# Two normalisations, a state-space scan, a mixture of experts and a projection, rewritten within one kernel of two layers

### What does this kernel compute?

```python
xn = _layernorm(x)                       # (8, 512, 256)
x = x + _L0_attn_ref(xn, ...) + _L0_ffn_ref(xn, ...)
xn = _layernorm(x)
x = x + _L1_attn_ref(xn, ...) + _L1_ffn_ref(xn, ...)

# _L0_attn_ref: in_proj 256 -> 1552, causal convolution of 4 taps, silu, then ssd forward and backward
Lmat = segsum_exp(A)     # out[i, j] = exp(sum_{k=j+1..i} A[k]) for i >= j, else 0; chunks of 128, 8 heads
Y_diag = jnp.einsum('bcln,bcsn,bhcls,bcshp->bclhp', C, B, Lmat, x)
# ... states carried over the chunks, gate, rms norm, out_proj 512 -> 256

# _L0_ffn_ref
h1 = jnp.maximum(jnp.einsum('th,ehf->etf', xt, W1) + b1[:, None, :], 0.0)   # 256 -> 1024
ye = jnp.einsum('etf,efh->eth', h1, W2) + b2[:, None, :]                    # 1024 -> 256
y = jnp.einsum('te,eth->th', onehot, ye) * gate[:, None]

# _L1_attn_ref
q = x @ Wq
latent_kv = (x @ Wk + x @ Wv) @ W_down_kv
k_rec, v_rec = latent_kv @ W_up_k, latent_kv @ W_up_v
```

### Which lines change?

- `normalise` keeps all 8 batches resident, writes its rows straight to their resident place, and software-pipelines the batches over the engines; the router's product is made turned (`width` x 512) and turned back. In layer 1 the turned rows stay resident (`xT_all`) too.
- `time_steps` turns the decays, takes their exponential and writes them to DRAM; `mamba` fetches them as rows broadcast to all partitions and makes the decay matrix as a scan over the decays on VectorE.
- `one_expert_each` makes the hidden rows turned, with 128 hidden units on the partitions, so that no turn follows; bias and relu are one instruction a piece, half on ScalarE and half on VectorE. The weights of the first product are fetched for each tile by the queue of SyncE; those of the second stay resident.
- `project` reads the resident `xT`; the decay table, the output weights, and the first queries, keys and values of attention are prepared or loaded in `project` and not at the head of `attend_and_experts`.

```diff
 # normalise
-    G = 2
-    TURNS = BATCH // G
+    NR = 4
-        x = s.sb("x", [P, G, CPB, D])
-        xn = s.sb("xn", [P, G, CPB, D])
-        xT = s.sb("xT", [P, G, KD, SEQ])
+        x = s.sb("x", [P, BATCH, CPB, D])
+        xT = xT_all if merge else s.sb("xT", [P, NR, KD, SEQ])
...
-                        sp.dma_start(xn_all[:, bass.ds((i * G + g) * CPB, CPB), :], xn[:, g]).then_inc(xn_kept[g], 16)
...
+                for n in range(BATCH + 3):
+                    if n < BATCH:
+                        moments(n)
+                    if 1 <= n <= BATCH:
+                        rows_out(n - 1)
+                    if n >= 3:
+                        keep(n - 3)
...
-                                mm = nc.tensor.matmul(psL[g][:, t], xT[:, g, k, t * P:(t + 1) * P], w[:, k],
-                                                      start=(k == 0), stop=(k == KD - 1))
+                        mm = nc.tensor.matmul(psL[b % 2][0:width, :], w[:, k], xT[:, at, k], start=(k == 0), stop=(k == KD - 1))
...
 # time_steps
+                nc.scalar.activation(aT[:, :, 1:P - 1], psA[:, :, 1:P - 1], ACT.Exp).then_inc(aT_ready, 1)
...
 # mamba
+                    sp.dma_start(am[:, v % NA, 1:1 + NH * P],
+                                 a_rows_d[row:row + NH, :].rearrange("h t -> (h t)").unsqueeze(0).to_broadcast([P, NH * P])
+                                 ).then_inc(am_in[v % NA], 16)
...
-                        for hf in range(2):
-                            nc.tensor.matmul(psS[hf][:], tri[1 - d][:], am[:, u % NA, 4 * hf:4 * hf + 4],
-                                             start=True, stop=True).then_inc(seg_ready, 1)
...
-                            nc.scalar.activation(L[:, u % 2, 4 * hf:4 * hf + 4], psS[hf][:], ACT.Exp).then_inc(seg_exped, 1)
...
-                        nc.gpsimd.tensor_tensor(am[:, u % NA], tri[d][:].unsqueeze(1).to_broadcast([P, NH, P]),
-                                                ab[:, d, t].unsqueeze(2).to_broadcast([P, NH, P]), ALU.mult).then_inc(am_ready, 1)
...
+                        v.tensor_tensor_scan(L[:, u % NL].rearrange("p h t -> p (h t)")[:, ::back],
+                                             am[:, u % NA, at:at + NH * P][:, ::back],
+                                             begin[:, d].rearrange("p h t -> p (h t)")[:, ::back], 0.0,
+                                             ALU.mult, ALU.add).then_inc(decayed, 1)
...
-                        v.tensor_tensor(L[:, u % 2], L[:, u % 2], Gm[:, d].unsqueeze(1).to_broadcast([P, NH, P]), ALU.mult).then_inc(L_ready, 1)
+                        v.tensor_tensor(L[:, u % NL], L[:, u % NL], gT[t % 2][:, d].unsqueeze(1).to_broadcast([P, NH, P]), ALU.mult).then_inc(L_ready, 1)
...
 # one_expert_each
-        w1 = s.sb("w1", [P, NE * W1N])
+        w1 = s.sb("w1", [P, NW, KD, DFF])
...
+                        at = sp.value_load(tile_expert[0:1, j:j + 1], min_val=0, max_val=NE - 1)
+                        sp.dma_start(w1[:, j % NW], w1_d[bass.ds(at, 1)].rearrange("o (k p) n -> p (o k) n", p=P)).then_inc(w1_in[j % NW], 16)
...
-                            mm = nc.tensor.matmul(psH[2 * b + hf][:], xT[:, b, k],
-                                                  w1[:, bass.ds(at * W1N + (k * DFF + hf * HALF), HALF)],
-                                                  start=(k == 0), stop=(k == KD - 1))
+                        for q in range(HALF):
+                            for k in range(KD):
+                                mm = nc.tensor.matmul(psH[j % 2][hf][:, q],
+                                                      w1[:, j % NW, k, (hf * HALF + q) * P:(hf * HALF + q + 1) * P], xT[:, j % 2, k],
+                                                      start=(k == 0), stop=(k == KD - 1))
...
-                            mm = nc.tensor.transpose(psT[hf][:, q], h[:, b, hf * HALF + q * P:hf * HALF + (q + 1) * P], C.ident[:])
...
+                turn_x(0)
+                for j in range(N + 1):
+                    if j < N:
+                        up(j)
+                    if j + 1 < N:
+                        turn_x(j + 1)
+                    if j:
+                        down(j - 1)
...
 # project
-                    sp.dma_start(xT[:, b % 2], xT_d[:, b * SEQ:(b + 1) * SEQ].rearrange("(k p) t -> p k t", p=P)).then_inc(xT_in[b % 2], 16)
...
+                    if b == BATCH // 2:
+
+                        for j in range(2):
+                            sp.wait_ge(stored[j][0], 16)
+                        sp.wait_ge(v_stored[0], 16)
+                        first.load_group(sp, 0)
+                        first.load_values(sp, 0)
+                for of in range(1, first.SLOTS):
+                    first.load_group(sp, of)
```

More of the change, by code:

```diff
@@ L180, in _ @@
             def _(sp):
+                sp.dma_start(x[:, 0], rows(x_d, 0)).then_inc(x_in[0], 16)
                 sp.dma_start(w[:], w_d.rearrange("(k p) n -> p k n", p=P)).then_inc(w_in, 16)
[L182 to L194, removed]
-                        sp.dma_start(xn_all[:, bass.ds((i * G + g) * CPB, CPB), :], xn[:, g]).then_inc(xn_kept[g], 16)
[L196 to L201, removed]
@@ L208, in _ @@
+                if merge:
+                    sp.wait_ge(x_kept, BATCH * 16)
+                    sp.wait_ge(xn_kept, BATCH * 16)
+                else:
+                    for j in range(NR):
+                        sp.wait_ge(xT_kept[j], BATCH // NR * 16)
             @block.vector
             def _(dve):
[L210 to L223, removed]
-                        for t in range(CPB):
[L225 to L252, removed]
@@ new lines, in _, with moments @@
+                v = nc.vector
+                c = Chain(dve, chain)
+                def moments(b):
+                    q = b % 2
+                    dve.wait_ge(x_in[b], 16)
+                    if merge:
+                        dve.wait_ge(gathered[b], CPB * 16)
+                        for t in range(CPB):
+                            at = b * CPB + t
+                            v.scalar_tensor_tensor(out=x[:, b, t], in0=got[:, b, t], scalar=merge[3][:, at:at + 1], in1=x[:, b, t],
+                                                   op0=ALU.mult, op1=ALU.add).then_inc(merged, 1)
+                        dve.wait_ge(merged, (b + 1) * CPB)
+                    for t in range(CPB):
+                        c.link(v.bn_stats(stats[:, q, t], x[:, b, t]))
+                    c.wait()
+                    even, odd = stats[:, q, :, 1], stats[:, q, :, 4]
+                    c.link(v.tensor_tensor(mean[:, b], even, odd, ALU.add))
+                    c.link(v.tensor_tensor(diff[:, q], even, odd, ALU.subtract))
+                    c.link(v.scalar_tensor_tensor(out=spread[:, q], in0=stats[:, q, :, 2], scalar=D * EPS, in1=stats[:, q, :, 5],
+                                                  op0=ALU.add, op1=ALU.add))
+                    c.wait()
+                    c.link(v.tensor_scalar(mean[:, b], mean[:, b], 0.5, None, ALU.mult))
+                    c.link(v.scalar_tensor_tensor(out=diff[:, q], in0=diff[:, q], scalar=0.25, in1=diff[:, q], op0=ALU.mult, op1=ALU.mult))
+                    c.wait()
+                    v.scalar_tensor_tensor(out=var[:, b], in0=spread[:, q], scalar=1.0 / D, in1=diff[:, q],
+                                           op0=ALU.mult, op1=ALU.add).then_inc(var_ready, 1)
@@ new lines, in rows_out, with keep @@
+                def rows_out(b):
+                    dve.wait_ge(rstd_ready, b + 1)
+                    for t in range(CPB):
+                        v.tensor_scalar(xn_all[:, b * CPB + t, :], x[:, b, t], mean[:, b, t:t + 1], rstd[:, b, t:t + 1],
+                                        ALU.subtract, ALU.mult).then_inc(xn_ready, 1)
+                def keep(b):
+                    dve.wait_ge(turned_back, b + 1)
+                    v.tensor_copy(logits[:, b * CPB:(b + 1) * CPB, :], psB[b % 2][:]).then_inc(logits_kept, 1)
@@ L266, in gather @@
                             in_offset=bass.IndirectOffsetOnAxis(ap=merge[1][:, at:at + 1], axis=0),
[L267 to L286, removed]
-                            roots(i, g)
+                            bounds_check=merge[2] - 1, oob_is_err=True).then_inc(gathered[b], 16)
@@ L289, in _, with root @@
+                def root(b):
+                    pool.wait_ge(var_ready, b + 1)
+                    nc.gpsimd.tensor_tensor(rstd[:, b], var[:, b], C.half[:, 0:CPB], ALU.pow).then_inc(rstd_ready, 1)
+                AHEAD = 2
+                for n in range(BATCH + AHEAD):
+                    if merge and n < BATCH:
+                        gather(n)
+                    if n >= AHEAD:
+                        root(n - AHEAD)
             @block.tensor
             def _(pe):
-                pe.wait_ge(w_in, 16)
@@ new lines, in products, with turn_back @@
+                def products(b):
+                    pe.wait_ge(xT_ready, (b + 1) * KD)
+                    if b >= 2:
+                        pe.wait_ge(lT_ready, b - 1)
```

(192 more changed lines are left out.)

437 lines of the change are left out of this document (172 added, 265 removed).

### What does the profiler show before the change?

The page is one execution under the profiler, slowest core; times in us unless marked ns, Lnnn a source line. Parts: engine busy times, 40 slices in busy tenths (PEclk is TensorE's granted clock), DMA queues, the critical chain, the costliest instruction groups (busy, mean ns, idle before and its releaser), DMA issues. The chain is left out here.

```text
span 2496.8 us, 33472 instructions
## 1 busy us (share of the span) xinstructions
PE 2000.7 (80%) x9708; PEld 1275.1 (51%) x9783; DVE 1435.3 (57%) x2884; ACT 1089.8 (44%) x2350; POOL 660.3 (26%) x604
## 2 busy tenths in 40 slices
PE   4269999999999969999953438399998999999787
PEld 4136566566566546666643213255565656655343
DVE  3436756656656632212224415678778777778995
ACT  1132442442442411111110004477778677787775
POOL 1155525525525522000033370000000000005670
PEclk9989999999999989999975558699999999999889
DMA  4320000000000037000046425933533526244840
GB/s 164 151 98 1 25 25 0 25 25 0 25 25 0 17 132 264 29 29 29 29 136 231 181 71 202 207 73 66 116 76 69 110 52 110 60 77 101 177 107 22
DMA packets 139229, 208.41 MB, mean 83 GB/s; under 512 B 21220, under 2 KB 106828, under 8 KB 138608
## 3 DMA queue, kind: packets, MB, share of 16 engines
q1 hardware_dynamic: 114512, 135.22, 20.7%
q0 software_dynamic: 24608, 71.88, 9.3%
HBM read 132.29 MB, written 75.76 MB: 83 GB/s over the span
## 5 line engine op out<-in xcount | busy, mean ns | idle before, releaser
L2009 ACT ACTIVATE att_prob<-att_scores,att_shift 128x512 f32<-128x512 f32 x512 | 376.3, 735 | 30.6 <-DVE att_shift L2080 25.0
L1901 PE MATMUL att_psT<-ident,att_prob 128*128 128x128 f32 x2048 | 312.1, 282 | 84.4 <-ACT att_pT L2018 66.2
L2018 ACT COPY att_pT<-att_psT 128x512 f32<-128x512 f32 x512 | 299.4, 585 | 170.2 <-PE att_psT L1901 166.3
L1901 PEld LDWEIGHTS att_psT<-ident,att_prob 128*128 128x128 f32 x2048 | 234.2, 143 | 262.7 <-ACT att_prob L2009 128.9
L2064 DVE TENSOR_SCALAR att_scores<-att_psS 128x1024 f32<-128x1024 f32 x256 | 312.8, 1222 | 47.1 <-ACT att_prob L2009 23.6
L2072 DVE CUSTOM_DVE_ANT_0 att_scores<-att_scores,att_decay 128x512 f32<-128x512 f32 x512 | 339.3, 688 | 0.0
L984 ACT ACTIVATE mamba_L<-mamba_psS 128x512 f32<-128x512 f32 x128 | 76.4, 597 | 303.9 <-PE mamba_psS L844 303.9
L1284 PE MATMUL ffn_psH<-ffn_w,ffn_xT 128*128 x312 | 146.7, 614 | 40.1 <-ACT ffn_xT L1331 28.5
L1891 PE MATMUL att_psS<-att_ks,att_qs 128*128 128x512 bf16 x438 | 141.1, 391 | 44.9 <-DMA att_ks<-k_parts 33.3
L1363 DVE TENSOR_TENSOR ffn_h<-ffn_psH,ffn_b 128x512 f32<-128x512 f32 x78 | 54.0, 692 | 159.1 <-PE ffn_psH L1284 159.1
L1303 PE MATMUL ffn_psY<-ffn_w,ffn_hT 128*128 x624 | 141.3, 379 | 0.8 <-DVE ffn_y L1372 0.8
(11 more groups left out here) (263 smaller groups left out, 3603.2 us busy)
## 6 DMA issues: line engine op xcount, KB each, us to landing
ffn_w<-in_w POOLq DMA_DIRECT2D x16, 1024.0 KB, 7.1
att_qs<-q_parts SPq DMA_DIRECT2D x256, 64.0 KB
att_ks<-k_parts SPq DMA_DIRECT2D x256, 64.0 KB
xn_all<-norm_xn SPq DMA_DIRECT2D x16, 512.0 KB
xnT<-norm_xT SPq DMA_DIRECT2D x16, 512.0 KB, 3.2
att_w<-in_inter POOLq DMA_DIRECT2D x7, 1024.0 KB, 5.5
att_w<-in_outer POOLq DMA_DIRECT2D x7, 1024.0 KB, 7.0
q_parts<-proj_parts SPq DMA_DIRECT2D x8, 768.0 KB, 3.8
```

Of the source, the lines that this page charges most:

```text
L1901: mm = nc.tensor.transpose(ps[:, k * P:(k + 1) * P], prob[:, n % NP, k * P:(k + 1) * P], C.ident[:])
L2009: nc.scalar.activation(prob[:, n % NP], scores[:, n % NCL], ACT.Exp, bias=shift[:, h % 2, t:t + 1], accum_out=total[:, of % 2, t, j:j + 1] ...
L2018: nc.scalar.copy(pT[:, h % HEADS_T, :, t * P:(t + 1) * P], bank_of("turn", n)[:].rearrange("p (k q) -> p k q", k=CPB)).then_inc(pT_ready, 1)
```

### How long did it take before?

| What | Value |
|---|---|
| median of 3 runs | 2497.95 us |
| the profiled execution: its own time / its span | 2498.57 / 2496.8 us |
| PE, DVE, ACT, POOL busy | 80%, 57%, 44%, 26% of the span |
| mean granted TensorE clock | 0.927 of full speed |
| stages in the trace | normalise 0 to about 102 us, mamba about 170 to 920, experts of layer 0 about 925 to 1271, normalise about 1275 to 1390, project about 1410 to 1580, attention and experts to the end |
| wait of the first score products for the keys (DMA att_ks) | 33.3 us |
| a tensor_tensor_scan of 32 elements in `route` | 213 ns |

### What did the forecast say?

The prediction took the kernel as stages that hardly overlap and priced each: 45 + 42 + 60 + 33 + 27 - 5 = 202 us saved, so about 2,295 us, 8 in 10 between 2,215 and 2,370.

### Faster or slower?

New time over old: 0.9151, so faster.

The changed kernel takes 2289.65 us (median of 8 runs, 2281.89 to 2294.44), the kernel before beside it 2500.45 us. The ratio is 0.9151, with a 95% interval of 0.9131 to 0.9171: 8.5% faster, some 211 us. The profiled execution spans 2290.8 us, against 2496.8 us.

The account below looks back on a forecast made before the run.

Parts of the forecast that it names:

- the term for the experts: Experts of layer 0: turning of hidden rows and wait for turned input leave; 0.85 us over 39 tiles, 33 us saved.
- the normalisations: Both normalisation stages: eight batches pipelined and stores dropped take 45 us off the first and 42 off the second.
- the projection: Projection stage of layer 1: the resident input saves 12 us, held down by the scatter.
- the start of attention: Head of the attention stage: 15 us of the 33 us wait for the first keys is saved.
- the deduction for the pieces: Experts of layer 0: making the first product in 128-wide pieces gives back some of the saving; 0.85 us a tile remains.
- the prediction's two terms: Experts of layer 0: turning of hidden rows (22.8 us over 22 tiles) and wait for turned input (17.1 us) both leave.
- part of TensorE's gain: State-space stage: about 17 us a batch of TensorE products leave; 7.5 us of 94 is kept, 60 us in all.
- VectorE then leads the second half of each batch: State-space stage: eight scans add 13 to 18 us a batch to VectorE, busy 57 of 94 us, so it leads there.

### Why was the prediction right, and which of its terms were not?

The prediction gave 2,295 us and the kernel takes 2289.65 us. The sum was right to 4 us in the traces (202 against 206), but partly by luck: the term for the experts was 40 us short (33 against 72.9), and those for the normalisations, the projection and the start of attention were together 32 us too large (114 against 82.1).

**The main cause of the outcome** is work and waiting taken off TensorE, in the layer 0 experts, where it sets the pace, and in the state-space stage, where it shares the pace with VectorE: they give 72.9 and 57.5 us of the 206. With the old expert stage put back alone the kernel took 2363.87 us, 74 us more. The two normalisations give another 66.3 us; that resident data and batches pipelined over the engines are the reason is argued from the traces, no run undid them.

**Experts: the mechanism was right, the size was not.** The prediction took 0.85 us a tile, from 1.04 us of turning and 0.75 us of waiting, less about a microsecond for products made in pieces of 128 columns. A tile went from 9.10 to 7.34 us, 1.76 us. The step that failed is the deduction for the pieces. The 1,248 piece records of the changed kernel hold TensorE for 148.1 us; the 312 wide ones took 146.7 us in the kernel before, with a wait in each tile, and 143.1 us once that wait was gone. So the pieces cost 0.04 to 0.13 us a tile and not 0.94; without a deduction the prediction's two terms give 1.79 us a tile, 70 us. The order of the work alone is worth more than its row of idle time showed: in the kernel before, turning the next input ahead of the hidden rows, with only the lag of the store changed beside it, brought the stage from 373.9 to 335.2 us, where the idle time for that input was 28.5 us. Most of the rest is busy time: the same 1,322 records hold TensorE for 324.1 us with the waits and for 314.4 us without. In the changed kernel, putting the turn last again cost 27.4 us. So of 72.9 us between 27 and 39 are the order's, and the rest, 34 to 46, comes with the turned product, in a rewrite that also fetches its weights and cuts the wait at the stage's head from 19.0 to 14.7 us. The weight fetches, 202 GB/s of traffic in the stage, made TensorE wait only for the first tile (7.4 us).

**State-space stage: right in size and, mostly, in reason.** The prediction said that the scan would take back part of TensorE's gain, and kept 7.5 us a batch; a batch fell by 7.0 us (93.5 to 86.5). It priced the scan at 1.6 to 2.2 us from a multiplication of the same width; the scan takes 2.29 us (146.5 us for 64), just above. But VectorE gained only 10.2 us a batch and not the scans' 18.3, since the masking of the products of B and C left it and its other work got shorter, which the prediction did not count. What it said next, that VectorE then leads the second half of each batch, is only partly so. With the scans cut in half, 8 us a batch less for VectorE, a batch fell by 5.7 us. With 5.4 us a batch of TensorE's products left out, it fell by 2.9 us. So 0.7 of VectorE's work and 0.5 of TensorE's reach the time; they hand the chunk back and forth.

The prediction had no term for the clock, and it matters here. Four windows of one batch of the changed kernel, in the order of the columns above:

```profile
422.00:428.00 6.00, 3.88 (x13) 1.75 (x13) 5.63 (x8) 0.00 (x0) 5.52 (x5) 1.00 0.00 0
428.00:434.00 6.00, 4.90 (x39) 4.07 (x37) 4.87 (x5) 0.00 (x0) 5.04 (x3) 1.00 0.06 24
434.00:440.00 6.00, 5.11 (x24) 5.11 (x25) 5.88 (x6) 0.93 (x3) 1.36 (x2) 0.58 0.26 70
440.00:446.00 6.00, 6.00 (x24) 4.97 (x24) 3.87 (x3) 0.00 (x0) 2.04 (x2) 0.50 0.24 81
```

TensorE, waiting on GpSimd and VectorE, is busy 3.9 and 4.9 of 6 us, and then its granted clock falls from 1.00 to 0.50, from 2.4 to 1.2 GHz. In this stage the kernel before has one fall a batch; the changed kernel has a second one like this in seven of its eight batches. In the eighth, at 348 us, such a pause was followed by none. The timeline of the microseconds from 434 shows what a fall does:

```profile
434.87 1.04 DVE L1187 TENSOR_TENSOR mamba_y<-mamba_y,mamba_yo 128x512 f32<-128x512 f32 x1
434.89 2.08 PE L899 MATMUL mamba_psY<-mamba_d_diag,mamba_near 128*128 128x128 f32 x8 [1.99 <-DVE mamba_y L1182]
...
436.56 2.28 DVE L1118 TENSOR_TENSOR_SCAN mamba_L<-mamba_am,mamba_begin 128x1024 f32<-128x1024 f32 x1
...
436.76 3.52 PE L904 MATMUL mamba_psY<-mamba_xdt,mamba_L 128*128 128x64 f32 x16
...
440.07 2.02 PE L913 MATMUL mamba_psO<-mamba_state,mamba_xc 128*128 128x512 f32 x2
```

Sixteen records take 3.5 us here, where 32 took 3.68 us just before the fall (at 428.30). So a busy TensorE is not a leading one: over six whole batches its busy time fell from 85.9 to 76.4 us a batch (515.67 and 458.39 us for six), 9.5 us, though 17 us of products had left. The other 7 us went, for the most part, into the same products made more slowly: the groups that both kernels have take 5.4 us a batch more, and the granted clock is 0.92 against 0.98. With the scan halved the product of 64 columns is back at 272 ns from 303, that of the carried state with 512 columns at 620 from 744, and the clock at 0.97. The Trainium skill, TensorE: Matmul & The Clock Gate, Part 1, gives these two levels, 1.2 and 2.4 GHz, and says that the lower is the default which activity releases; the rows above show both levels. Of the 5.7 us a batch that halving the scan gave, 4.3 are busy time of the same products and 1.4 idle time of TensorE. How much of it is the clock and how much the plain wait is not settled for all that: no run changed one without the other.

**Normalisations: right in mechanism, too large (45 and 42 us against 32.0 and 34.3).** For the first, the prediction read the stage as 102 us long, but it ends at 83.7; the rest was the router. What is left is 4.6 us a batch, which VectorE sets for the most part: its two passes of 1.4 us and its small steps fill it but for 0.9 us, in which it waits for TensorE's turned router rows. The prediction had about 6 us a batch. For the second, the 32 gathers of GpSimd, 1.03 us each, ran from 1281.1 to 1354.9 us before and run from 1122.6 to 1170.4 us now, 26 of the 34.3 us; they still span two thirds of the 75 us.

**Projection and the start of attention: 15.8 us against 27.** The resident input does not help while GpSimd scatters. The waits of this stage, after the change (engine and what it waited for, us in total, times, longest):

```profile
DVE proj_qk L1621 <- DMA norm_got<-ys,slot: 55.5, 3, 31.8
PEld proj_psQ L1532 <- issue: 39.0, 55, 22.4
ACT proj_latT L1574 <- issue: 32.9, 2, 31.5
```

VectorE still sits idle 55.5 us in three long waits, while the rows are being scattered (before: 53.7 us in three, of 22.9, 7.7 and 23.1 us). The named releaser is inferred and had long been done; that the scatter is the cause was not tested. Moving the first loads of attention ahead brought 5.3 of the 15 us: scores begin 21.1 us after the projection's last store, and not 26.4.

### What carries over to other kernels?

Where a stage's leading engine waits once a tile for a small copy, move that small operation one step earlier before rewriting the product: here, this alone gave 38.7 us, a third more than the idle time shown. When work moves from TensorE to an engine that answers it inside each step, do not count on all of the gain: here 7 of 17 us a batch came back, TensorE waited more, its granted clock fell from 0.98 to 0.92, and the products that stayed got slower. Read a stage's length from its own first and last instruction, not from windows that hold the next stage.

### What did the runs show of the hardware?

- A scan over 1,024 float32 elements takes 2.28 us and over 512 takes 1.22 us (medians), 2.1 ns an element, where a multiplication of 1,024 takes 1.20 us. The Trainium skill, Vector Engine (DVE) Microarchitecture Reference, section 4.3, says that the scan uses a bubble step so that an element's result is ready before the next enters; 1.9 times the time of the multiplication would agree with one bubble an element, which no run here separates.
- The multiplication by the products of B and C took 1.24 us in the median and up to 2.69 us with both operands in SBUF, while GpSimd made the masks beside it; with one operand in PSUM it took 1.19 to 1.22 us throughout. Which of the two differences did it was not tried.
- Float32 products of 128 columns took 3% more than those of 512 for the same work when they followed one another without a wait in each tile: 148.1 us against 143.1 us. With a wait in each tile those of 512 took 146.7 us.
- The granted clock fell from 1.00 to 0.50 in a stretch where TensorE was busy 8.8 of 12 us and its longest idle time was 2.0 us.
